# Six-layer transformer stage: key and query projections issued as one step, six exponential tiles instead of five, the first feed-forward matrix in two steps of two products, and new parameters for the order of the work

## The diff under test

Three parts of stage 6 change. The key and query products of a layer pass become one step `rp2` that takes two banks and two `R6` tiles at once and emits both products back to back; the remainder of `rope`, now `turn`, runs for each as before. The first feed-forward matrix is issued in two steps that take two banks each and emit two products. `P6` has six tiles instead of five; for that the space of `V8` of two batches moves to `wB`, where it is counted. The Gelu, the products and the sums themselves stay as they were. Besides, `ORDER` has new parameters for stages 2, 4, 5 and 6 (stage 6: 27 turns instead of 13, another seed, `spread` 0.0009 instead of 0.0455, `stagger` 17.3999 instead of 16.5506, and biases for 15 more names), so that the order of the instructions is another in those stages. Only the line of stage 2 is shown of these.

```diff
 ORDER = {
...
-    "2": dict(lag=0.1051, weight=0.0869, even=0.0112, held=0.0148, table=3.8853, apart=79.7054, spread=0, seed=6934, turns=((19, 3017, 0.0), (841, 8716, 0.2), ), keep=0.1826, bias={"S": 0.338, "TAV": -0.222, "TVV": -0.473, "TAb": 0.317, "TVA": -0.135, "VTV": 0.073, "TVAV": -0.045, "T": 0.087, "TA": 0.013, "VTA": -0.004, "VGVTV": -0.035, "rb": 0.35, "ya": -0.547}),
+    "2": dict(lag=0.1051, weight=0.0869, even=0.0112, held=0.0148, table=3.8853, apart=40.9759, spread=0, seed=6934, turns=((841, 8716, 0.2), ), keep=0.1826, bias={"S": 0.338, "TAV": -0.222, "TVV": -0.473, "TAb": 0.317, "TVA": -0.135, "VTV": 0.073, "TVAV": -0.045, "T": 0.087, "TA": 0.013, "VTA": -0.004, "VGVTV": -0.035, "rb": 0.35, "ya": -0.547, "pv": -0.417, "s2z": -0.088, "wo": 0.0}),
...
-        P6 = Bufs([carve(1024).rearrange("p (a q) -> p a q", a=2) for _ in range(5)])
+        for e in six:
+            e.V8 = cos[e.i].ar[:, 4096:4960] if e.i < 2 else wB[:, LCOLS + 864 * (e.i - 2):LCOLS + 864 * (e.i - 1)]
+            e.V8 = e.V8.rearrange("p (k q r) -> p k q r", k=4, q=8)
+        spare[1][1] += 1728
         R6 = Bufs([carve(1536) for _ in range(3)])
+        P6 = Bufs([carve(1024).rearrange("p (a q) -> p a q", a=2) for _ in range(6)])
         for e in six:
-            e.V8 = cos[e.i].ar[:, 4096:4960] if e.i < 2 else carve(864)
-            e.V8 = e.V8.rearrange("p (k q r) -> p k q r", k=4, q=8)
             e.y = carve(512).rearrange("p (t d) -> p t d", t=4)
...
             (U, R), t = yield Want([("T", 0.96 * ncol / 512), ("V", 2.2 * ncol / 1024 + .12)], [banks, R6], t, name="rp")
             emit("rp", n, ww, src, skey, ncol, U, R)
             banks.give(U, t[1])
-            _, t = yield Want([("S", 1.3)], after=t[1], name="rx")
+            return (yield from turn(n, R, ch, ncol, S, runs, sfree, t[1]))
+
+        def turn(n, R, ch, ncol, S, runs, sfree, t):
+
+            _, t = yield Want([("S", 1.3)], after=t, name="rx")
             emit("rx", ch, n, ncol, R)
...
             got = {}
+            nk_, nq_ = uid(), uid()
+            (Uk, Rk, Uq, Rq), tr = yield Want([("T", 1.85), ("V", 2.4)], [banks, R6, banks, R6], t, name="rp2")
+            emit("rp", nk_, w["k"], zt.ap, key, 512, Uk, Rk)
+            emit("rp", nq_, w["q"], zt.ap, key, 512, Uq, Rq)
+            banks.give(Uk, tr[1] - 1.15)
+            banks.give(Uq, tr[1])
 
             def keys():
-                got["k"] = yield from rope(f"k{b}", w["k"], zt.ap, key, 512, c.KS, KR, [c.ks_free], t)
+                got["k"] = yield from turn(nk_, Rk, f"k{b}", 512, c.KS, KR, [c.ks_free], tr[1] - 1.15)
 
             def queries():
-                got["q"] = yield from rope(f"q{b}", w["q"], zt.ap, key, 512, c.QS, QR, [c.qs_free], t)
+                got["q"] = yield from turn(nq_, Rq, f"q{b}", 512, c.QS, QR, [c.qs_free], tr[1])
...
-            for i in range(4):
-                (u,), th = yield Want([("T", .95), ("A", .69, "gelu")], [banks], t, name="fx1")
-                emit("fx1", m, i, zt if i == 3 else None, zt.ap, key, w["f1"][:, 128 * i:128 * i + 128],
-                     w["f1b"][:, i:i + 1], u, (h, h2)[i // 2], hs[i])
-                banks.give(u, th[1])
+            for i in (0, 2):
+                us, th = yield Want([("T", 1.85), ("A", 1.3, "gelu")], [banks, banks], t, name="fx1")
+                for k, u in enumerate(us):
+                    emit("fx1", m, i + k, zt if i + k == 3 else None, zt.ap, key, w["f1"][:, 128 * (i + k):128 * (i + k) + 128],
+                         w["f1b"][:, i + k:i + k + 1], u, (h, h2)[i // 2], hs[i + k])
+                    banks.give(u, th[1] - .6 * (1 - k))
```

More of the change, by code:

```diff
@@ L30 @@
     "3": dict(lag=0.0519, weight=0.2668, even=0.0003, held=0, table=1.5015, apart=9.6377, spread=0.0, seed=6502, turns=((152, 1344, 0.1), (155, 662, 1.0), ), turn=0.0489, keep=None, bias={"TA": 0.2, "T": -0.701, "S": 0.96, "VG": -1.263, "TVb": -0.441, "TAV": 0.396, "V": 0.115, "A": 0.443, "G": -0.007, "TVG": 0.863, "TVV": -0.148, "TVA": -0.394, "zs": 0.066, "av": -0.58, "dv": 0.772, "re2": 0.027, "rb": 0.917, "lnt": -2.405, "s3g": 0.007, "dm": 0.134, "ln": -0.578}),
-    "4": dict(lag=0.0827, weight=0.0782, even=0.0072, held=0.0117, table=1.5571, apart=19.5039, spread=0.05, seed=6951, turns=((49, 9902, 0.0), (151, 8298, 0.0), (173, 626, 0.0), (2483, 354, 1.0), ), keep=0.1759, bias={"T": -0.006, "VG": -0.176, "A": 0.076, "VGVTV": 0.259, "TVA": 0.218, "TAV": 0.235, "G": -0.112, "": -0.004, "pq": -0.015, "ms": -0.195, "re2": -0.018}),
@@ L32 @@
-    "5": dict(lag=0.0459, weight=0.0, even=0.0065, held=0.012, table=3.6948, apart=0, spread=0.4587, seed=2311, turns=((420, 2869, 0.3), ), shift=-24.819, keep=0.0, bias={"G": 0.872, "TVA": -0.769, "TAV": 0.707, "S": 0.899, "VG": -1.033, "TV": 0.596, "T": 1.359, "V": -1.043, "TA": 0.476, "TVAV": 0.305, "VTA": 0.117, "i6m": 0.925, "xadd": -1.505, "ev": -0.074, "pk": 0.426, "s5h": -0.902, "rw": 0.779, "ff2": 0.585}),
-    "6": dict(lag=0.0395, weight=0.0031, even=0.0016, held=0.2616, table=1.3751, apart=55.0617, spread=0.0455, seed=6743, stagger=16.5506, turns=((373, 3296, 0.0), (490, 1805, 0.0), (511, 7933, 0.8), (514, 5177, 0.0), (516, 1267, 0.0), (816, 7891, 0.0), (949, 9532, 0.0), (958, 5677, 0.0), (1726, 8689, 0.0), (1752, 3222, 0.4), (1759, 2517, 0.0), (1994, 4585, 0.0), (3104, 2291, 0.0), ), keep=None, bias={"T": 0.244, "S": -0.259, "VTA": -0.191, "TVb": -0.054, "A": -0.534, "VG": -0.932, "G": -0.369, "TA": -0.046, "TAb": -0.043, "TAV": 0.222, "TVAV": 0.253, "TVV": 0.107, "V": -0.062, "TVG": 0.358, "TVA": 0.238, "o8": 0.005, "rx": -0.028, "vc": -0.003, "s7e": -0.73}),
+    "4": dict(lag=0.0827, weight=0.0782, even=0.0072, held=0.0117, table=1.5571, apart=14.62, spread=0.05, seed=6951, turns=((151, 8298, 0.0), (1822, 8319, 0.1), (2483, 354, 1.0), ), keep=0.1872, bias={"T": -0.006, "VG": -0.176, "A": 0.076, "VGVTV": 0.259, "TVA": 0.218, "TAV": 0.235, "G": -0.112, "": -0.004, "pq": -0.015, "ms": -0.195, "re2": -0.049, "load": 0.005, "sa": -0.137, "ff2": -0.019, "yg": -0.721}),
@@ new lines @@
+    "5": dict(lag=0.0006, weight=0.0, even=0.0125, held=0.0068, table=3.6948, apart=0.0, spread=0.5226, seed=3893, turns=((35, 1122, 0.0), (393, 8223, 0.1), ), shift=-24.819, keep=0.1789, bias={"G": 0.872, "TVA": -0.769, "TAV": 0.707, "S": 0.899, "VG": -1.033, "TV": 0.596, "T": 1.359, "V": -1.043, "TA": 0.476, "TVAV": 0.305, "VTA": 0.117, "i6m": 0.626, "xadd": -1.505, "ev": 0.104, "pk": 0.426, "s5h": -0.902, "rw": 0.779, "ff2": 0.585, "mt": 0.409, "rb": 0.929, "s5f": 0.883, "rv": -1.022, "s5g": -0.682, "wo": 0.658, "lnz": -1.784, "lnt": 0.515, "mxc": -0.03, "pq": 0.422, "dv": 0.463, "av": 1.352, "pv": 0.411, "yb": -1.104}),
@@ new lines @@
+    "6": dict(lag=0.0435, weight=0.0022, even=0.0016, held=0.1776, table=1.3751, apart=55.0617, spread=0.0009, seed=8358, stagger=17.3999, turns=((373, 3296, 0.0), (432, 2744, 0.0), (514, 5177, 0.0), (516, 1267, 0.0), (723, 527, 0.0), (816, 7891, 0.0), (951, 1134, 0.0), (976, 5677, 0.0), (1039, 677, 0.0), (1108, 3220, 0.0), (1274, 2754, 0.3), (1447, 6364, 0.8), (1681, 9609, 0.0), (1750, 1427, 0.1), (1752, 3222, 0.4), (1759, 2517, 0.0), (1761, 7535, 1.0), (1820, 7183, 0.2), (1937, 3655, 0.0), (2406, 5534, 0.0), (3197, 2756, 0.0), (3247, 936, 0.0), (3703, 840, 0.2), (3841, 6938, 0.8), (3921, 2882, 0.8), (3936, 6338, 0.2), (4004, 7915, 0.1), ), keep=None, bias={"T": 0.244, "S": -0.259, "VTA": -0.191, "TVb": -0.054, "A": -0.534, "VG": -0.932, "G": -0.369, "TA": -0.046, "TAb": -0.043, "TAV": 1.805, "TVAV": 0.253, "TVV": 0.107, "V": -0.062, "TVG": 0.358, "TVA": 0.238, "o8": 0.004, "rx": -0.022, "vc": -0.003, "s7e": -0.963, "s7a": -0.147, "xadd": 0.337, "v8": -0.068, "ex2": 0.309, "s7w": -0.01, "s7c": -0.158, "ln": -0.931, "lay": -0.689, "ex1": -1.309, "": -0.247, "ex2v": -0.239, "mw": -0.236, "m8t": -0.235, "lay7": 0.143, "out": -0.443}),
```

## What the kernel has to compute

```python
def _L3_xcond_ref(x, noise_emb, context, ...):      # x (4, 512, 128), context (4, 77, 128)
    for i in range(NL):
        xn = _adaln(x, noise_emb, n1_w[i], n1_b[i])
        q, k, v = jnp.split(xn @ qkv_w[i].T, 3, axis=-1)
        q = _rope(q.reshape(B, L, H, HD))
        k = _rope(k.reshape(B, L, H, HD))
        v = v.reshape(B, L, H, HD)
        x = x + _attn(q, k, v, src_mask).reshape(B, L, D) @ so_w[i].T
        xn = _adaln(x, noise_emb, n2_w[i], n2_b[i])
        q = _rope((xn @ cq_w[i].T).reshape(B, L, H, HD))
        k = _rope((context @ ck_w[i].T).reshape(B, LC, H, HD))
        v = (context @ cv_w[i].T).reshape(B, LC, H, HD)
        x = x + _attn(q, k, v, ctx_mask).reshape(B, L, D) @ co_w[i].T
        xn = _adaln(x, noise_emb, n3_w[i], n3_b[i])
        h = jax.nn.gelu(xn @ f1_w[i].T + f1_b[i], approximate=False)
        x = x + (h @ f2_w[i].T + f2_b[i])
    return x
```

## Where the time went without the edit

| engine | busy, us | share of the span |
|---|---|---|
| TensorE (PE) | 3484.0 | 88% |
| VectorE (DVE) | 2487.5 | 63% |
| ScalarE (ACT) | 2256.9 | 57% |
| GpSimd (POOL) | 1386.4 | 35% |

### One profiled run, no edit

The page is one execution under the profiler, slowest core; times in us unless marked ns, Lnnn a source line. Parts: engine busy times, 40 slices in busy tenths (PEclk is TensorE's granted clock), DMA queues, the critical chain, the costliest instruction groups (busy, mean ns, idle before and its releaser), DMA issues.

```text
span 3938.9 us, 59375 instructions
## 1 busy us (share of the span) xinstructions
PE 3484.0 (88%) x23052; PEld 1605.5 (41%) x23052; DVE 2487.5 (63%) x4794; ACT 2256.9 (57%) x3261; POOL 1386.4 (35%) x1395
## 2 busy tenths in 40 slices
PE   7878999998899899989977888888989988988888
PEld 5667343443734444445542323333323322322334
DVE  6653544444465455544659877878877878777745
ACT  5524554553355545554215666777767766776774
POOL 4343434443345113520022233433433433442322
PEclk8989999999999999999988999999999999999998
DMA  3021100000210010011122121221221221221100
GB/s 125 12 74 54 49 17 23 7 22 25 78 37 23 29 34 6 23 48 34 33 58 56 26 53 34 64 53 34 64 54 34 62 56 34 54 63 34 41 25 20
DMA packets 154203, 164.32 MB, mean 42 GB/s; under 512 B 42233, under 2 KB 126409, under 8 KB 152214
## 3 DMA queue, kind: packets, MB, share of 16 engines
q1 hardware_dynamic: 150852, 154.23, 13.8%
q0 software_dynamic: 3072, 6.30, 0.5%
HBM read 67.42 MB, written 12.59 MB: 20 GB/s over the span
## 4 chain that ended last, share of the span: by engine, by line
PE 56%; DVE 23%; ACT 7%; POOL 6%; issue 3%; DMA 3%; SPq 2%; DVEq 0%; POOLq 0%; ACTq 0%
PE ps L2008 7%; PE ps L2024 7%; PE ps L2217 5%; DVE c0sm L2981 4%; DVE c1sm L2981 3%; ACT wA L2466 3%; PE ps L2203 2%; PE ps L2161 2%; PE ps L1949 2%; PE ps L2056 2%; PE ps L2261 2%; PE ps L2253 2%; PE ps L1891 2%; PE ps L1881 2%; PE ps L2011 2%
## 5 line engine op out<-in xcount | busy, mean ns | idle before, releaser
L2466 ACT ACTIVATE wA<-ps 128x1024 f32<-128x1024 f32 (+1 forms) x770 | 769.3, 1022 | 267.9 <-PE ps L2203 261.9
L2981 DVE TENSOR_REDUCE c0sm<-ps 128x2 f32<-128x1024 f32 x384 | 456.2, 1220 | 123.2 <-PE ps L2161 121.1
L2981 DVE TENSOR_REDUCE c1sm<-ps 128x2 f32<-128x1024 f32 x384 | 457.5, 1220 | 104.0 <-PE ps L2161 100.3
L2757 DVE TENSOR_REDUCE c1sm<-ps 128x2 f32<-128x1024 f32 x128 | 153.0, 1221 | 153.5 <-PE ps L1973 151.1
L2466 ACT ACTIVATE wB<-ps 128x1024 f32<-128x1024 f32 (+1 forms) x190 | 194.3, 1023 | 64.7 <-PE ps L2203 63.6
L2757 DVE TENSOR_REDUCE c0sm<-ps 128x2 f32<-128x1024 f32 x128 | 152.4, 1220 | 99.3 <-PE ps L1973 97.3
L2217 PE MATMUL ps<-wA,c1m 128*18 128x512 f32 (+1 forms) x1224 | 205.6, 611 | 2.9 <-ACT wA L2466 1.5
L1743 PE MATMUL ps<-CST 128*128 128x256 bf16 x1315 | 189.5, 298 | 10.3 <-DMA CST<-in_cst 7.5
L3118 POOL TENSOR_SCALAR c1sm<-c1sm 128x4 f32<-128x4 f32 x40 | 7.9, 198 | 527.3 <-DVE c1sm L2538 526.9
L2203 PE MATMUL ps<-c0ar 64*128 64x512 bf16 (+1 forms) x864 | 167.7, 393 | 27.5 <-DVE c1sm L2988 7.2
L2203 PE MATMUL ps<-c1ar 64*128 64x512 bf16 (+1 forms) x864 | 167.8, 391 | 26.8 <-DVE c0sm L2981 11.8
(11 more groups left out here) (961 smaller groups left out, 7987.6 us busy)
## 6 DMA issues: line engine op xcount, KB each, us to landing
c0ar<-c0m SPq DMA_DIRECT2D x216, 128.0 KB, 2.4
c1ar<-c0m SPq DMA_DIRECT2D x216, 128.0 KB, 2.4
c0m<-c0m SPq DMA_DIRECT2D x288, 64.0 KB, 2.0
c0m<-rscr SPq DMA_DIRECT2D x96, 128.0 KB, 3.0
c1m<-rscr SPq DMA_DIRECT2D x96, 128.0 KB, 3.0
wA<-in_x SPq DMA_DIRECT2D x1, 4112.0 KB, 21.8
wA<-in_x SPq DMA_DIRECT2D x1, 4096.0 KB, 13.9
wA<-in_lay SPq DMA_DIRECT2D x3, 1090.0 KB, 5.1
```

Source lines behind the costliest of these rows:

```text
L2466: e.activation(P.ap[0:n, :, :], u.ap[0:n, :].rearrange("p (a q) -> p a q", a=2), ACT.Exp, scale=S8).then_inc(*A(("P8", n0, s, k), free=[u]))
L2757: e.tensor_reduce(c.sm[:, 2 * (g % 2), 2 * j:2 * j + 2], u.ap.rearrange("p (h k) -> p h k", h=2)[:, :, 0:n], AX, ALU.max, negate=True).the ...
L2981: e.tensor_reduce(c.mneg[:, j, :, s // 4, s % 4], u.ap.rearrange("p (a k) -> p a k", a=2), AX, ALU.max, negate=True).then_inc(*V(free=[u]))
```

## Timing with the edit

New time over old: 1.014, so slower.

The changed kernel took 3992.78 us (median of four runs, 3987.2 to 4000.41) against 3935.59 us for the kernel before: a ratio of 1.014, interval 1.0121 to 1.0158. It is 57 us slower; the forecast was 28 us faster.

The account below looks back on a forecast made before the run. The prediction took TensorE to bound stage 6 and summed 8 us (fewer matmul changes), 16 us (idle time) and 4 us (stages 2, 4, 5) to 28 us: 3936 - 28 = 3908 us, range 3868 to 3952 us.

Parts of the forecast that it names:

- A kernel bound by TensorE at a granted clock of 0.96, with that clock left as it was in the sum: Stage 6: TensorE is the bound, busy 1288.63 of 1500 us at clock 0.96; only idle time and matmul-kind changes can be won.
- 16 us from the sixth tile and the new order, as 6% of the idle time: Stage 6: sixth exponential tile and new order win 6% of about 270 us TensorE idle time, 16 us, an unsized estimate.
- 8 us from fewer changes between kinds of matmul: Stage 6 projections and feed-forwards: joined products save changes of about 0.2 us each, bound 14 us, counted as 8 us.
- 4 us for stages 2, 4 and 5: Stages 2, 4 and 5, whose order is new: a gain of 4 us for the three together.
- Slower at 3978 us, if steps that take two banks starve the scores: Stage 6 score stream: one more 0.7 us wait at each of 72 joined steps costs 50 us; chance of slower 0.22.

## Looking back

### Why the prediction was wrong

The cause of the loss is the new order of stage 6, the six layers. The three parts of the code (key and query products side by side, feed-forward products in pairs, a sixth exponential tile) put into the old order by replaying its choices, with 7 of the 24 pairs of key and query products left apart, took 3935.69 us, 0.999 of the kernel before (0.9974 to 1.0006). The same code, with the order planned anew by the old parameters, took 4044.57 us, 1.0272 of it; with the parameters that came with the change it took 3992.78 us, 1.014 of it. The planner picks the step with the lowest key each time, so a step that takes two banks, or one more tile, shifts the picks behind it; the order that the old parameters had picked out was lost, and the new parameters won back about half (52 of some 105 us). Which part of the code shifts the picks was not separated, and two newly planned orders do not show that every other one loses.

The new order loses the time, by the sum of its parts, mostly by TensorE's clock. Take the stretch from the first to the last matmul of the attention scores, 1782.9 us before and 1830.7 after, which is 47.8 of the 55.9 us between the two profiles. TensorE was at half clock (1.2 instead of 2.4 GHz) for 195 us of it instead of 85, and by the instructions of the trace it worked in 181 us of these against 77. Half of that difference, 52 us, is what the same work should take longer. Its work, the busy time without dummy matmuls (matmuls of no use that the plan puts where it expects a wait), rose by 39 us, from 1556.9 to 1596.0, so the rest of it got 13 us shorter. Dummy matmuls fell by 8 us and TensorE's idle time rose by 16 us (215.5 to 231.9): 52 - 13 - 8 + 16 = 47 us. The sum closes by construction, as the 13 us are its remainder. A part of them is fewer changes between kinds of matmul: neighbours in the trace come from different lines of the kernel 2619 times against 2715, and at 0.1 us a change (1.06 against 0.96 us for a product in the kernel before) 96 changes make some 10 us, an estimate. So the idle time, which the forecast looked at, moved by 16 us, and the clock behind it by some 52.

That the clock sets the length of the work, and does not merely go with it, is shown with the order held: with dummy matmuls in the gaps of the changed kernel, time at half clock fell by 58.7 us (195.2 to 136.5) and the work by 30.6 us, 0.52 for each, or by 22.3 us, 0.38 for each, if time in which dummies overlap other matmuls is counted to the work. The Trainium skill, in "TensorE: Matmul & The Clock Gate", section "Terms", takes the penalty of a clock that passes K of every N pulses as about the throttled time multiplied by 1 - K/N, one half at half clock. This trace agrees roughly, with 0.38 to 0.52. The kernel as a whole did not get measurably faster by this (3989.57 us, ratio 1.0134, 1.0106 to 1.0163), because the dummies ran 27 us beyond the gaps. So the clock's price is measured, but that it can be had back without another order is not shown.

The runs of one and the same kernel point the same way. Over 32 runs the time of the kernel before follows its mean clock (correlation 0.9): at 0.965 a run took 3924.24 us, at 0.955 one took 3949.56, and a line through all gives 0.33 us for each us at half clock. The changed kernel was at half clock for 120 us more in the whole launch (429 against 309, averages of all runs); by that line this makes some 40 of its 57 us, an estimate. Such a trend alone cannot tell a cause from what goes along with it.

Step by step:

- *A kernel bound by TensorE at a granted clock of 0.96, with that clock left as it was in the sum.* This step failed. TensorE was the bound, but the clock is a result of the order: 0.98 over the score stretch before, 0.95 after, worth some 52 us for the same work. The forecast priced idle time at its own length only. A wait can cost twice: after a wait of 2.34 us at 3225 us, matmuls took 0.63 us instead of 0.38.
- *16 us from the sixth tile and the new order, as 6% of the idle time.* This failed too. No row carried it, and its sign was wrong: TensorE's idle time rose by 16 us. With the old order held, the tile brought nothing that can be measured (it is in the 0.999 of the code in the old order), and the new order cost 57 us with the new parameters, more with the old.
- *8 us from fewer changes between kinds of matmul.* The reading was right: a pair of products takes 1.92 us in the changed kernel too. But with all 72 pairs moved together and the order otherwise kept, the kernel took 1.0004 of the kernel before (0.9989 to 1.002), which leaves 4 us at most, so the 8 us did not show.
- *4 us for stages 2, 4 and 5.* With the early stages' old parameters put back, the changed kernel took 3992.7 us, the same, but with an interval (1.0106 to 1.018) too wide for 4 us. Stage 6 began at 2021.7 to 2022.6 us in three profiles with the new parameters and at 2011.6 to 2018.4 us in five with the old, so the gain is not borne out.
- *Slower at 3978 us, if steps that take two banks starve the scores.* That the time came within 15 us of this is luck. The joined products in the old order starve nothing, and in the changed kernel TensorE's idle time directly ahead of the projections and the first feed-forward matrix was 5.4 us in all instead of 1.3, and within 2 us behind them 5.0 us in all instead of 6.8, where 50 us were to be lost. The forecast's own range ended at 3952 us, below this path.

The Trainium skill's page "TensorE: Matmul & The Clock Gate", section "HAM oscillation — how this bites in real kernels", tells of a kernel whose clock fell in each wait for a transfer. Here a transfer ended the wait of 2.34 us at 3225 us, while the fall at 2452 us followed three waits of 0.35 to 0.58 us for reductions, so the trace agrees in part. In the 5 us ahead of the 22 falls in the stretch TensorE had been idle for 1.9 us on average, against 0.6 us in an average 5 us of it; which of the waits of the new order bring the clock down was not separated by a run.

### What to carry to other kernels

Where a program's order comes from a greedy planner, a change of one step can change the whole order: replay the old choices with the new code, and plan the new code with the old parameters, before anything is said of the change itself. When TensorE bounds, read the granted clock of the stage beside its idle time, and price a wait by the matmuls behind it too. Dummy matmuls can raise the clock (59 us less at half clock here), but only those that fit inside the gap are free: 27 us of them did not fit, and the time stayed the same.

### What was not expected of the hardware

TensorE lost the full clock 22 times in the midst of a phase in which it was busy for 87% of the time (1598.76 of 1830.7 us), and stayed at 1.2 GHz for up to 17 us at a time while it worked nearly without a pause (22.14 of the 25 us at 3225). Such time added up to 85 us of 1,783 in the faster order and to 195 us of 1,831 in the slower one. With 590 dummy matmuls (82 us), nearly all of them put into the gaps, the changed kernel was still at half clock for 137 us.
